# Graph-network kernel, collecting stage: relu on ScalarE and row add on GpSimd in place of one VectorE operation

## The chip, the cores and the metric

The kernel runs on one core of a Trainium2 chip. The metric is the device time of one execution in microseconds (us), as the median over runs. The engines are named as in the profile: PE is TensorE, DVE is VectorE, ACT is ScalarE, POOL is GpSimd, SP is SyncE, which issues DMAs.

## The reference, cut to what matters

Four graph layers run one after the other over 50000 nodes and 50000 edges with 128 features. Each ends in a layer norm over a row. The change lies in the last layer:

```python
srcs = alphas[rels] * srcs_dense[rels, src]        # one message per edge
vrps = vrps.at[dst].add(srcs)                      # summed at the target node
dsts = vfts @ update
vrps = vrps.at[dst].add(dsts[dst])                 # own row x update, once for each incoming edge
x = _layernorm(x + jax.nn.relu(vrps), axis=-1)     # the output
```

## The kernel before, in words

The rows are cut into 98 groups of 512 (4 tiles of 128 rows, G = 4). The stages run one after the other; the last two are `messages()`, which writes the edges' messages in order of their targets, and `collect()`, the collecting stage, in which the change lies.

For a group q, `collect()` does this. SP loads the group's own rows (`xin`) and its messages (`ring`). POOL multiplies the own rows by their count of incoming edges (`xc`, L1572). PE transposes the result (L1587), and ACT copies the transpose out of PSUM (`xT`, L1632). DVE builds selection matrices by comparing target numbers with a row of indices (`sel`, `build_sel`, L454; one comparison of 128x1024, and for the 13 groups that reach into a third message tile a further one of 128x512). PE multiplies selection by messages and adds `xT` times `upd` on top (`window_sums`, L416 and L420, into PSUM tile `sums`). DVE takes the larger of `sums` and zero and adds the own row (`u`, L1652), then takes row statistics (`bn_stats` L469, `bn_aggr` L475, `rv` L479 and L483). ACT takes the root (L1626), DVE the shift (`nm`, L1664), ACT normalizes tile by tile (`yo`, L1621) and issues the store.

The order is written by hand. A function `step(s, m, on)` per engine is run for s = 0, 1, 2, ...; in step s an engine does its parts for the groups that lie a fixed lag behind. `sweep` writes the first 10 steps out, runs a loop whose body holds 8 steps (11 iterations), and writes the last ones out:

```python
COUNT, SEL, TURN, SUM, MIX, STAT, ROOT, SHIFT, NORM, STORE = 0, 1, 1, 2, 3, 4, 5, 6, 7, 8
```

So in step s, DVE does in this order: `sel` of group s-1, `u` of s-3, `bn_stats` of s-4, `nm` of s-6, `bn_aggr`, `rv` and its reciprocal of s-4. ACT does: store of s-8, `yo` of s-7, root of s-5, `xT` of s-1. POOL does `xc` of s. PE does the transposes of s-1 and the sums of s-2. `sums`, `xc`, `xT` have two buffers, `u` and `sel` four. At the head of each loop iteration PE also reads the ring offsets of 8 groups into registers (`windows`, L390). Engines meet by semaphores only: PE's sums of group q wait for the `u` of q-2 (`mix`), for `sel` and `xT` of q; `u` of q waits for the sums of q and for `yo` of q-4.

Of the kernel before, what the change touches and what calls it, by code (L numbers as in the profile page):

```python
# [7 lines left out]
ALU = mybir.AluOpType  # L8
ACT = mybir.ActivationFunctionType
AX = mybir.AxisListType  # L10

P = 128
G = 4
WIN = 3
RING = 8
# [7 lines left out]
def build(nc, x, src, dst, ea1, ea2, etype, eps, W1, b1, W2, b2, gamma, beta,  # L23
          cW1, cb1, cW2, cb2, rel_w, comp, aw1, ab1, aw2, ab2, update, out):
    N, D = x.shape
# [36 lines left out]
    def nth(q, slot, ring, inc=16):  # L62

        return (q - slot) * (inc // ring) + inc

    with ExitStack() as whole:
# [64 lines left out]
        with ExitStack() as ctx:  # L131
            sem, open_block = phase(ctx)
# [1386 lines left out]
        def collect():  # L1519
          with ExitStack() as ctx:  # L1520
            sem, open_block = phase(ctx)

            def sb(name, shape, dt=F32):
                return ctx.enter_context(nc.sbuf_tensor("col_" + name, shape, dt))
# [8 lines left out]
            xT = [sb(f"xT{i}", [P, G * P]) for i in range(2)]  # L1533
            u = [sb(f"u{i}", [P, G, D]) for i in range(4)]
            yo = [sb(f"yo{i}", [P, G, D]) for i in range(2)]
            st = [sb(f"st{i}", [P, G, 6]) for i in range(2)]
            mv = [sb(f"mv{i}", [P, G, 2]) for i in range(4)]
            rv, rs, nm = ([sb(f"{n}{i}", [P, G]) for i in range(k)] for n, k in (("rv", 2), ("rs", 4), ("nm", 2)))
# [5 lines left out]
            msg_in = [sem(f"col_msg_in{i}") for i in range(RING)]  # L1544
            x_in = [sem(f"col_x_in{i}") for i in range(RING)]
            y_out = [sem(f"col_y_out{i}") for i in range(2)]
            passed = sem("col_dve_passed")
            block = open_block()
            COUNT, SEL, TURN, SUM, MIX, STAT, ROOT, SHIFT, NORM, STORE = 0, 1, 1, 2, 3, 4, 5, 6, 7, 8
            LATE = SUM - LAG_HI  # L1550

            @block.sync
# [11 lines left out]
            @block.gpsimd  # L1564
            def _(pool):
                def step(s, m, on):
                    if on(COUNT):
                        q, b, slot = s - COUNT, (m - COUNT) % 2, (m - COUNT) % RING
                        pool.wait_ge(x_in[slot], nth(q, slot, RING))
                        if on(COUNT + 2):  # L1570
                            pool.wait_ge(x_turned, q - 1)
                        nc.gpsimd.tensor_tensor(xc[b][:], xin[:, slot, :, :],  # L1572
                                                cnt[:, bass.ds(q * G, G)].unsqueeze(2).to_broadcast([P, G, D]),
                                                ALU.mult).then_inc(xc_ready, 1)
                sweep(step, COUNT)(pool)

            @block.tensor
            def _(pe):
                kept = []
                def step(s, m, on):  # L1580
                    if on(TURN):
                        q, b = s - TURN, (m - TURN) % 2
                        pe.wait_ge(xc_ready, q + 1)
                        if on(TURN + 2):
                            pe.wait_ge(xT_ready, q - 1)
                        for t in range(G):
                            ins = nc.tensor.transpose(xTp[b][:, t, :], xc[b][:, t, :], ident[:])  # L1587
                        ins.then_inc(x_turned, 1)
                    if on(SUM):
                        q, b = s - SUM, (m - SUM) % 2  # L1590
                        where = windows(q, (m - SUM) % UNROLL, kept)
                        if on(LATE):
                            last = (m - LATE) % RING
                            pe.wait_ge(msg_in[last], nth(s - LATE, last, RING))
                        first_groups(pe, q, msg_in, [16] * LAG_HI)
                        pe.wait_ge(sel_ready, q + 1)
                        pe.wait_ge(xT_ready, q + 1)
                        if on(SUM + 2):
                            pe.wait_ge(mix, q - 1)
                        window_sums(pe, where, sel[(m - SUM) % 4], ring, [sums[b][:, t, :] for t in range(G)], sums_ready,  # L1600
                                    lambda t: (xT[b][:, t * P:(t + 1) * P], upd[:]))
                sweep(step, SUM)(pe)

            @block.scalar
            def _(act):
                def step(s, m, on):
                    if on(STORE):
                        q, b = s - STORE, (m - STORE) % 2
                        act.wait_ge(y_ready, G * (q + 1))
                        if isinstance(q, int) and q == NG - 1:  # L1610
                            act.dma_start(grouped(out, q, FULL * P), yo[b][:, 0:FULL, :]).then_inc(y_out[b], 16)
                            act.dma_start(out[(q * G + FULL) * P:N, :], yo[b][0:REST, FULL, :]).then_inc(y_tail, 16)
                        else:
                            act.dma_start(grouped(out, q), yo[b][:]).then_inc(y_out[b], 16)
                    if on(NORM):
                        q, b, c = s - NORM, (m - NORM) % 2, (m - NORM) % 4
                        act.wait_ge(nm_ready, q + 1)
                        if on(NORM + 2):
                            act.wait_ge(y_out[b], nth(q - 2, b, 2))
                        for t in range(G):  # L1620
                            nc.scalar.activation(yo[b][:, t, :], u[c][:, t, :], ACT.Identity, bias=nm[b][:, t:t + 1],  # L1621
                                                 scale=rs[c][:, t:t + 1]).then_inc(y_ready, 1)
                    if on(ROOT):
                        q, b = s - ROOT, (m - ROOT) % 2
                        act.wait_ge(stat, 10 * (q + 1))
                        nc.scalar.activation(rs[(m - ROOT) % 4][:], rv[b][:], ACT.Sqrt).then_inc(rs_ready, 1)  # L1626
                    if on(TURN):
                        q, b = s - TURN, (m - TURN) % 2
                        act.wait_ge(x_turned, q + 1)
                        if on(TURN + 2):  # L1630
                            act.wait_ge(sums_ready, q - 1)
                        nc.scalar.copy(xT[b][:], xTp[b][:].rearrange("p t d -> p (t d)")).then_inc(xT_ready, 1)  # L1632
                sweep(step, STORE)(act)
                for b in range(2):
                    act.wait_ge(y_out[b], 16 * NG // 2)
                act.wait_ge(y_tail, 16)

            @block.vector
            def _(dve):
                def step(s, m, on):  # L1640
                    if on(SEL):
                        q = s - SEL
                        if on(SEL + 4):
                            dve.wait_ge(sums_ready, q - 3)
                        build_sel(dve, q, sel[(m - SEL) % 4], sel_ready)
                    if on(MIX):
                        q, b, slot = s - MIX, (m - MIX) % 2, (m - MIX) % RING
                        dve.wait_ge(sums_ready, q + 1)
                        dve.wait_ge(x_in[slot], nth(q, slot, RING))
                        if on(MIX + 4):  # L1650
                            dve.wait_ge(y_ready, G * (q - 3))  # L1651
                        nc.vector.scalar_tensor_tensor(out=u[(m - MIX) % 4][:], in0=sums[b][:], scalar=0.0, in1=xin[:, slot, :, :],  # L1652
                                                       op0=ALU.max, op1=ALU.add).then_inc(mix, 1)
                    if on(STAT):
                        q, b = s - STAT, (m - STAT) % 2
                        dve.wait_ge(mix, q + 1)
                        dve.sem_inc(passed, 1)
                        tile_stats(u[(m - STAT) % 4], st[b], stat)
                    if on(SHIFT):
                        q, b, c = s - SHIFT, (m - SHIFT) % 2, (m - SHIFT) % 4  # L1660
                        dve.wait_ge(rs_ready, q + 1)
                        if on(SHIFT + 2):
                            dve.wait_ge(y_ready, G * (q - 1))
                        nc.vector.scalar_tensor_tensor(out=nm[b][:], in0=mv[c][:, :, 0], scalar=-1.0,  # L1664
                                                       in1=rs[c][:], op0=ALU.mult, op1=ALU.mult).then_inc(nm_ready, 1)
                    if on(STAT):
                        q, b, c = s - STAT, (m - STAT) % 2, (m - STAT) % 4
                        merge_stats(dve, q, st[b], mv[c], stat, passed)
                        guard_var(dve, q, mv[c], rv[b], stat)
                    if on(STAT):  # L1670
                        q, b = s - STAT, (m - STAT) % 2
                        invert_var(dve, q, rv[b], stat)
                sweep(step, SHIFT)(dve)

        collect()


# [26 lines left out]
```

## Time and profile before

| | us |
|---|---|
| median of 3 runs | 4020.43 (4016.97 to 4023.38) |
| the profiled execution | 4025.41 |
| its span | 4023.7 |
| PE / DVE / ACT / POOL busy over the span | 3198.8 / 2811.9 / 2421.6 / 2804.5 |
| collecting stage: first transpose on PE to the end of the span | 3610.4 to 4023.7 |
| mean granted TensorE clock | 0.919 |

The collecting stage is the last tenth of the span. Its 98 groups pass at about 4 us each. Busy shares over the whole span mix stages with other limits, so only windows of this stage are read in what follows. The name of a tile carries the stage's prefix `col_`.

### The profile page before, as it was taken

The numbers are of one execution on the slowest core, as the hardware profiler recorded it, in microseconds if no ns is written. First come the engines' busy times: TensorE is split into PE (matmuls) and PEld (weight loads), VectorE is DVE, ScalarE is ACT, GpSimd is POOL, SyncE is SP. The second block draws the span as 40 slices with busy tenths as digits, with TensorE's granted clock in tenths as the row PEclk, the third lists the DMA queues.
The fourth block names the chain that finished last, engine by engine and source line by source line (L and its number), as shares of the span: only waits on it lengthen the run. The fifth ranks groups of instructions, "written<-read, shape, count | busy, mean of one in ns | idle before, by whom it ended". The sixth has DMA issues, their size and how long they took to land. (4 is left out here: it accounts for less than half of the span.)

```text
span 4023.7 us, 96949 instructions
## 1 busy us (share of the span) xinstructions
PE 3198.8 (79%) x19081; PEld 2524.3 (63%) x19082; DVE 2811.9 (70%) x10005; ACT 2421.6 (60%) x7362; POOL 2804.5 (70%) x2512
## 2 busy tenths in 40 slices
PE   0988888867999995666664666666999999979887
PEld 0877777756888884666664666663444444438886
DVE  3789889883444334666674766674888888879998
ACT  0566666664666664666664666664666666645555
POOL 3888777727777756888875887885888888842321
PEclk9999999988999997887887878887999999989999
DMA  1233333324444435666653444442222222236664
GB/s 53 79 102 107 99 106 103 97 66 129 134 132 132 132 97 147 180 184 179 174 152 97 140 133 136 137 123 65 63 63 63 63 63 63 63 82 187 201 195 142
DMA packets 741386, 469.11 MB, mean 117 GB/s; under 512 B 53348, under 2 KB 709519, under 8 KB 741103
## 3 DMA queue, kind: packets, MB, share of 16 engines
q1 hardware_dynamic: 419246, 207.71, 18.2%
q0 software_dynamic: 63296, 129.40, 11.6%
q10 hardware_dynamic: 258560, 128.39, 11.1%
q8 instruction: 158, 2.59, 0.3%
q14 instruction: 126, 1.02, 0.1%
HBM read 311.03 MB, written 154.25 MB: 116 GB/s over the span
## 5 line engine op out<-in xcount | busy, mean ns | idle before, releaser
L416 PE MATMUL gcn_sums<-gcn_ring,gcn_sel 128*128 x3344 | 543.1, 307 | 272.2 <-DMA gcn_ring<-yz_t,gcn_idx 124.7
L1395 PE MATMUL msg_rel<-msg_relw,msg_xsT 128*128 128x512 f32 x1568 | 725.5, 606 | 16.5 <-DVE msg_odd L1495 16.4
L416 PEld LDWEIGHTS gcn_sums<-gcn_ring,gcn_sel 128*128 128x128 f32 x3344 | 486.8, 217 | 295.2 <-issue 291.6
L1440 ACT ACTIVATE msg_parts<-msg_rel,msg_coef 128x128 f32<-128x128 f32 x1568 | 447.0, 368 | 307.7 <-PE msg_rel L1395 307.7
L1395 PEld LDWEIGHTS msg_rel<-msg_relw,msg_xsT 128*128 128x128 f32 x1568 | 282.5, 190 | 383.2 <-issue 235.5
L416 PE MATMUL appnp_sums<-appnp_ring,appnp_sel 128*128 x1672 | 328.4, 331 | 222.8 <-DMA appnp_ring<-y_t,appnp_idx 81.5
L454 DVE TENSOR_TENSOR gcn_sel<-dst_win,iota_row 128x1024 f32<-128x1024 f32 (+1 forms) x222 | 255.1, 1158 | 342.6 <-PE gcn_sums L416 332.6
L385 POOL DMA_INDIRECT gin_ring<-in_x,gin_idx x352 | 410.4, 1166 | 103.3 <-issue 90.2
L385 POOL DMA_INDIRECT msg_xs<-x_t,msg_sidx x352 | 407.0, 1156 | 94.6 <-issue 94.6
L385 POOL DMA_INDIRECT gcn_ring<-yz_t,gcn_idx x352 | 397.6, 1129 | 101.1 <-issue 88.9
L385 POOL DMA_INDIRECT appnp_ring<-y_t,appnp_idx x352 | 395.5, 1123 | 101.0 <-issue 90.4
L385 POOL DMA_INDIRECT gcn_ring<-y_t,gcn_idx x352 | 371.8, 1056 | 105.6 <-issue 102.3
L416 PEld LDWEIGHTS appnp_sums<-appnp_ring,appnp_sel 128*128 128x128 f32 x1672 | 281.1, 235 | 242.9 <-issue 240.5
L1572 POOL TENSOR_TENSOR col_xc<-col_xin,cnt 128x512 f32<-128x512 f32 x98 | 113.2, 1155 | 285.8 <-PE col_xTp L1587 269.5
L416 PE MATMUL col_sums<-col_ring,col_sel 128*128 x1672 | 269.4, 287 | 47.0 <-issue 38.9
L416 PEld LDWEIGHTS col_sums<-col_ring,col_sel 128*128 128x128 f32 x1672 | 229.1, 196 | 61.1 <-issue 59.2
L1621 ACT ACTIVATE col_yo<-col_u,col_nm,col_rs 128x128 f32<-128x128 f32 x392 | 161.5, 482 | 161.4 <-DVE col_nm L1664 160.9
L1343 POOL TENSOR_TENSOR msg_parts<-msg_parts 128x1024 f32<-128x1024 f32 x98 | 231.7, 2365 | 28.1 <-ACT msg_parts L1440 26.0
L416 PE MATMUL gin_sums<-gin_ring,gin_sel 128*128 x1672 | 210.5, 279 | 38.7 <-DMA gin_ring<-in_x,src_idx 33.7
L1491 DVE TENSOR_SCALAR msg_even<-msg_rel,msg_coef 128x128 f32<-128x128 f32 x392 | 133.6, 341 | 152.5 <-PE msg_rel L1395 152.5
L710 PE MATMUL gin_zTp<-ident,gin_agg 128*128 128x128 f32 x784 | 168.8, 299 | 86.1 <-ACT gin_agg L794 53.1
L1170 ACT ACTIVATE gcn_v<-gcn_sums,gcn_dscale 128x128 f32<-128x128 f32 x392 | 110.9, 364 | 207.1 <-PE gcn_sums L420 202.3
(223 smaller groups left out, 8501.9 us busy)
## 6 DMA issues: line engine op xcount, KB each, us to landing
y_t<-gin_yo ACTq DMA_DIRECT2D x98, 256.0 KB
gcn_yin<-y_t SPq DMA_DIRECT2D x98, 256.0 KB, 3.0
yz_t<-gcn_yo ACTq DMA_DIRECT2D x98, 256.0 KB, 2.4
gcn_yin<-yz_t SPq DMA_DIRECT2D x98, 256.0 KB, 3.1
gcn_rin<-y_t SPq DMA_DIRECT2D x98, 256.0 KB, 4.0
y_t<-gcn_yo ACTq DMA_DIRECT2D x98, 256.0 KB
appnp_yin<-y_t SPq DMA_DIRECT2D x98, 256.0 KB, 2.9
x_t<-appnp_yo ACTq DMA_DIRECT2D x98, 256.0 KB
```

The costliest lines, as they stand in the source:

```text
L385: nc.gpsimd.indirect_dma_start(out=tabs[0][:, m * G + t, 0:D], out_offset=None, in_=tabs[1][:, :], in_offset=bass.IndirectOffsetOnAxis(ap= ...
L416: ins = nc.tensor.matmul(sums[t], sel[:, i * G + t, :], rows[:, bass.ds(((where[t] + i) & last) * (D + 1), sums[t].shape[-1])], start=(i = ...
L454: return nc.vector.tensor_tensor(sel[:, first:first + n, :], dst_win[:, bass.ds(q * (G * WIN) + first, n)].unsqueeze(2).to_broadcast([P, n ...
L710: nc.tensor.matmul(to, agg[b][:, t, 0:D], ident[:], start=True, stop=False)
L1170: nc.scalar.activation(v[b][:, t, :], sums[b][:, t, :], ACT.Copy, scale=dscale[:, bass.ds(q * G + t, 1)]).then_inc(v_ready, 1)
L1343: nc.gpsimd.tensor_tensor(half, half, parts[w][:, 2:4, :, :], ALU.add).then_inc(rested, 1)
L1395: ins = nc.tensor.matmul(rel[t % 2][:, h * B // 2:(h + 1) * B // 2, :].rearrange("p b d -> p (b d)"), xsT[:, c, t * P:(t + 1) * P], relw[: ...
L1440: nc.scalar.activation(parts[c][:, i - DV, t, :], rel[t % 2][:, i, :], ACT.Copy, scale=coef[:, c, t, i:i + 1]).then_inc(scaled, 1)
L1491: ins = nc.vector.tensor_scalar(to, rel[t % 2][:, i, :], coef[:, c, t, i:i + 1], None, ALU.mult)
L1572: nc.gpsimd.tensor_tensor(xc[b][:], xin[:, slot, :, :], cnt[:, bass.ds(q * G, G)].unsqueeze(2).to_broadcast([P, G, D]), ALU.mult).then_inc ...
L1621: nc.scalar.activation(yo[b][:, t, :], u[c][:, t, :], ACT.Identity, bias=nm[b][:, t:t + 1], scale=rs[c][:, t:t + 1]).then_inc(y_ready, 1)
```

## The change

The one DVE operation `u = max(sums, 0) + xin` becomes two: ACT writes `rl = relu(sums)` from PSUM to a new tile in SBUF with two buffers, and POOL adds `xin` to it. Each has its own place in the steps, so every later part moves one step back.

```diff
+            rl = [sb(f"rl{i}", [P, G, D]) for i in range(2)]
...
-            COUNT, SEL, TURN, SUM, MIX, STAT, ROOT, SHIFT, NORM, STORE = 0, 1, 1, 2, 3, 4, 5, 6, 7, 8
+            COUNT, SEL, TURN, SUM, RELU, MIX, STAT, ROOT, SHIFT, NORM, STORE = 0, 1, 1, 2, 3, 4, 5, 6, 7, 8, 9
...
@@ gpsimd, behind xc in the step
+                    if on(MIX):
+                        q, b, slot = s - MIX, (m - MIX) % 2, (m - MIX) % RING
+                        pool.wait_ge(rl_ready, q + 1)
+                        if on(MIX + 4):
+                            pool.wait_ge(y_ready, G * (q - 3))
+                        nc.gpsimd.tensor_tensor(u[(m - MIX) % 4][:], rl[b][:], xin[:, slot, :, :],
+                                                ALU.add).then_inc(mix, 1)
-                sweep(step, COUNT)(pool)
+                sweep(step, MIX)(pool)
@@ tensor, ahead of the sums
-                            pe.wait_ge(mix, q - 1)
+                            pe.wait_ge(rl_ready, q - 1)
@@ scalar, behind xT in the step
+                    if on(RELU):
+                        q, b = s - RELU, (m - RELU) % 2
+                        act.wait_ge(sums_ready, q + 1)
+                        if on(RELU + 2):
+                            act.wait_ge(mix, q - 1)
+                        nc.scalar.activation(rl[b][:], sums[b][:], ACT.Relu).then_inc(rl_ready, 1)
@@ vector, behind sel in the step
-                    if on(MIX):
-                        q, b, slot = s - MIX, (m - MIX) % 2, (m - MIX) % RING
-                        dve.wait_ge(sums_ready, q + 1)
-                        dve.wait_ge(x_in[slot], nth(q, slot, RING))
-                        if on(MIX + 4):
-                            dve.wait_ge(y_ready, G * (q - 3))
-                        nc.vector.scalar_tensor_tensor(out=u[(m - MIX) % 4][:], in0=sums[b][:], scalar=0.0, in1=xin[:, slot, :, :],
-                                                       op0=ALU.max, op1=ALU.add).then_inc(mix, 1)
```

## Rows read from the trace of the kernel before

**Rows 1.** Busy time in two windows of the collecting stage (start:end, length, each engine).

```profile
3760.00:3820.00 60.00, 52.67 (x445) 51.13 (x444) 57.25 (x211) 33.37 (x91) 18.93 (x16) 0.97 0.69 200
3820.00:3880.00 60.00, 51.43 (x417) 48.82 (x416) 57.10 (x209) 33.03 (x90) 16.56 (x15) 0.97 0.67 193
```

**Rows 2.** Timeline of DVE, one step (start us, us, engine, line, operation).

```profile
3911.68 1.23 DVE L454 TENSOR_TENSOR col_sel<-dst_win,iota_row 128x1024 f32<-128x1024 f32 x1
3912.83 0.69 DVE L1652 SCALAR_TENSOR_TENSOR col_u<-col_sums,col_xin 128x512 f32<-128x512 f32 x1
...
3913.44 0.86 DVE L469 BATCH_NORM_STATS2 col_st<-col_u 128x6 f32<-128x128 f32 x4
3914.22 0.15 DVE L1664 SCALAR_TENSOR_TENSOR col_nm<-col_mv,col_rs 128x4 f32<-128x4 f32 x1
...
3914.87 0.17 DVE L479 TENSOR_SCALAR col_rv<-col_mv 128x4 f32<-128x4 f32 x1
...
3915.21 1.22 DVE L454 TENSOR_TENSOR col_sel<-dst_win,iota_row 128x1024 f32<-128x1024 f32 x1
```

**Rows 3.** Groups of DVE instructions, kept by shape, 3610 to 4024.

```profile
L454 DVE TENSOR_TENSOR col_sel<-dst_win,iota_row 128x1024 f32<-128x1024 f32 x95 | 124.2, 1307 | 4.4 <-issue 4.3
...
L1664 DVE SCALAR_TENSOR_TENSOR col_nm<-col_mv,col_rs 128x4 f32<-128x4 f32 x98 | 36.6, 373 | 1.2 <-ACT col_rs L1626 1.2
L479 DVE TENSOR_SCALAR col_rv<-col_mv 128x4 f32<-128x4 f32 x98 | 19.9, 203 | 3.4
...
L454 DVE TENSOR_TENSOR col_sel<-dst_win,iota_row 128x512 f32<-128x512 f32 x13 | 12.3, 943 | 0.0
```

**Rows 4.** Timeline of PE, transposes that open a step.

```profile
3708.58 0.60 PE L1587 MATMUL col_xTp<-ident,col_xc 128*128 128x128 f32 x4
...
3714.26 0.60 PE L1587 MATMUL col_xTp<-ident,col_xc 128*128 128x128 f32 x4
...
3717.37 0.60 PE L1587 MATMUL col_xTp<-ident,col_xc 128*128 128x128 f32 x4
...
3721.32 0.60 PE L1587 MATMUL col_xTp<-ident,col_xc 128*128 128x128 f32 x4
...
3999.66 0.60 PE L1587 MATMUL col_xTp<-ident,col_xc 128*128 128x128 f32 x4
```

**Rows 5.** Timelines of POOL and DVE where their operations meet.

```profile
3897.94 1.04 POOL L1572 TENSOR_TENSOR col_xc<-col_xin,cnt 128x512 f32<-128x512 f32 x1 [2.98 <-PE col_xTp L1587]
...
3898.18 0.82 DVE L1664 SCALAR_TENSOR_TENSOR col_nm<-col_mv,col_rs 128x4 f32<-128x4 f32 x1
...
3918.75 1.23 DVE L454 TENSOR_TENSOR col_sel<-dst_win,iota_row 128x1024 f32<-128x1024 f32 x1
...
3919.10 1.78 POOL L1572 TENSOR_TENSOR col_xc<-col_xin,cnt 128x512 f32<-128x512 f32 x1 [1.77 <-PE col_xTp L1587]
```

**Rows 6.** Instructions of single lines (count: shortest/median/longest in ns, first and last start).

```profile
L1652 DVE SCALAR_TENSOR_TENSOR col_u<-col_sums,col_xin x98: 676/690/693, 3619.2 to 4009.3; 128x512 f32<-128x512 f32 x98
...
L1572 POOL TENSOR_TENSOR col_xc<-col_xin,cnt x98: 1038/1039/2025, 3608.5 to 3992.6; 128x512 f32<-128x512 f32 x98
...
L693 POOL TENSOR_TENSOR gin_xb<-gin_xin,b2r x98: 1257/1277/1610, 108.0 to 849.1; 128x512 f32<-128x512 f32 x98
...
L1632 ACT COPY col_xT<-col_xTp x98: 558/563/587, 3611.5 to 4002.2; 128x512 f32<-128x512 f32 x98
...
L755 ACT ACTIVATE gin_hT<-gin_hTp,b1c x98: 687/687/688, 108.0 to 871.9; 128x512 f32<-128x512 f32 x98
...
L1626 ACT ACT_TABLE_LOAD  x1: 1283/1283/1283, 3623.3 to 3623.3; - x1
```

**Rows 7.** Timeline of the stage's end.

```profile
4007.51 1.65 ACT L1621 ACTIVATE col_yo<-col_u,col_nm,col_rs 128x128 f32<-128x128 f32 x4 [1.61 <-DVE col_nm L1664]
...
4009.30 0.69 DVE L1652 SCALAR_TENSOR_TENSOR col_u<-col_sums,col_xin 128x512 f32<-128x512 f32 x1 [0.93 <-ACT col_yo L1621]
...
4015.18 1.65 ACT L1621 ACTIVATE col_yo<-col_u,col_nm,col_rs 128x128 f32<-128x128 f32 x4 [0.42 <-DVE col_nm L1664]
...
4017.33 1.65 ACT L1621 ACTIVATE col_yo<-col_u,col_nm,col_rs 128x128 f32<-128x128 f32 x4 [0.51 <-DMA out<-col_yo]
```

More of the change, by code:

```diff
@@ L1546, in collect @@
             y_out = [sem(f"col_y_out{i}") for i in range(2)]
-            passed = sem("col_dve_passed")
+            passed, rl_ready = sem("col_dve_passed"), sem("col_rl_ready")
             block = open_block()
-            COUNT, SEL, TURN, SUM, MIX, STAT, ROOT, SHIFT, NORM, STORE = 0, 1, 1, 2, 3, 4, 5, 6, 7, 8
+            COUNT, SEL, TURN, SUM, RELU, MIX, STAT, ROOT, SHIFT, NORM, STORE = 0, 1, 1, 2, 3, 4, 5, 6, 7, 8, 9
             LATE = SUM - LAG_HI
```

## The prediction

> **What bounds the kernel now.** Only the collecting stage changes, so I began with busy time by window there, not with the page's shares. DVE is busy 57.1 to 57.3 us of each 60, PE 51 to 53, ACT 33, POOL 17 to 19 [rows 1]. The reader is to see an engine at 95% with a second one close behind it: shortening DVE's work can only pay until PE is the bound.
>
> Next the timeline, for what one step costs each engine. On DVE a step in which nothing is in the way goes from one `sel` to the next in 3915.21 - 3911.68 = 3.53 us; of this `u` takes 3913.44 - 3912.83 = 0.61 [rows 2]. On PE a step that waits for nobody takes 3717.37 - 3714.26 = 3.11 us, the next one, in which PE's sums wait for `mix`, 3.95 [rows 4]. Between 3721.32 and 3999.66 I count 30 steps of about 3.8 to 4.1 us that have no third message tile in them: PE loses some 0.85 us in each, 25 us in all. The loop body holds 8 steps, and the nine iterations between 3708.58 and 3999.66 take (3999.66 - 3708.58) / 9 = 32.34 us each [rows 4].
>
> Both engines' own sums over an iteration can be set beside that. PE: the step that crosses the head of the loop, where the offsets are read, takes 3714.26 - 3708.58 = 5.68 us at the least [rows 4] and 6.81 as the mean of its nine values; seven more at 3.12 are 21.8; the third message tile adds 0.9 us to 13 groups of 98, 0.95 per iteration. Sum 29.6 us. DVE: 8 x 3.53 = 28.2; the 128x512 comparison, 0.68 us undisturbed, for 13 of 98 groups, 0.7; and a third part, which the next paragraph explains, 3.0. Sum 31.9 of the 32.34 measured. DVE is the bound, PE 2.7 us behind.
>
> The third part is blocking. `nm` is a 128x4 operation of 0.15 us [rows 2], but its mean is 0.373 [rows 3]: when POOL's `xc` runs, it takes 0.82 [rows 5]. And where DVE's `sel` came first, `xc` takes 1.78 us in place of 1.04 [rows 5]. They exclude each other. `xc` keeps DVE out for about (3898.18 + 0.67) - 3897.94 = 0.9 us, `sel` keeps POOL out for (3919.10 + 0.74) - 3918.75 = 1.09 us. Over the stage DVE loses 98 x (0.373 - 0.148) = 22 us in `nm`, 95 x (1.307 - 1.225) = 7.8 in the large `sel`, 3.5 in the small one, 98 x (0.203 - 0.170) = 3.2 in `rv` [rows 3], 36.6 us together: 0.37 us per group, or 41% of each hold of 0.9 us. `u`, however, is never lengthened: 676 to 693 ns over all 98 [rows 6]. So the change takes from DVE an operation that POOL can't block, and gives POOL one that can block three others.
>
> The Trainium skill (SBUF — State Buffer, "Who interferes with whom") says that VectorE and GpSimd share a port pair, given to one instruction for all its length, and that a VectorE instruction with two SBUF inputs contends with a GpSimd one that reads SBUF while one with a single SBUF input does not. By that rule `sel` and `nm` are blocked and `u`, whose first input is in PSUM, is not; the trace agrees, with 0.15 against 0.82 us for `nm` and at most 0.693 for `u`.
>
> **The change part by part.** Removed: 98 `u` on DVE, 0.61 us of each step. The undisturbed step falls to 2.92 us.
>
> Added on ACT: 98 Relus of 128x512 out of PSUM. Not in the trace in this form; the nearest rows are the copy of the same shape, 0.563, and a Relu with a bias operand, 0.687 [rows 6]. I take 0.56. ACT's step is `yo` and root at 1.65 + 0.1, `xT` 0.56, now 0.56 more, 2.9 us. It was at 33 of 60 us [rows 1], so this costs nothing while a step takes over 2.9 us; below that, ACT would be next.
>
> Added on POOL: 98 additions of 128x512 with two SBUF inputs. Bounds: 1.04 us, as `xc`, and 1.28, as the addition in the first layer [rows 6]. I take 1.26, with a hold of 1.12 (less the same 0.14 as `xc`). POOL's own sum, 2.3 us per step, is no bound; what it blocks is.
>
> The Trainium skill (GPSIMD Engine Reference, "Engine selection") speaks against this: a two-input elementwise operation is about 2x slower on GpSimd than on VectorE. By it the addition would be an estimated 2 x 0.69 = 1.38 us, and its hold 0.12 us longer than mine.
>
> What blocking does to DVE: POOL's holds are now 0.9 + 1.12 = 2.02 us per step. A DVE step has two free stretches that matter: 0.85 us from the release of `sel` to `nm`, and some 0.5 us from `nm` to `rv` [rows 2]. At best one addition sits in the first (waits to 1.12, costs 0.27) and one `xc` in the second (costs about 0.38): 2.92 + 0.65 = 3.57 us. At the rate that the trace has, 41% of a hold, it costs 0.83: 3.75. Both one behind the other ahead of `nm`: 2.92 + 2.02 + 0.14 - 0.85 = 4.23. I take 3.75, since only this end rests on a measured rate. An iteration is then 8 x 3.75 + 0.7 = 30.7 us, still above PE's 29.6. Gain 32.34 - 30.7 = 1.64 us, in nine iterations 14.8. In the steps before 3708 I count none: the iteration there took 30.2 us and was PE's own already.
>
> Waits. PE now waits for `rl` of q-2 in place of `u`: ACT can deliver it 1.1 us after a transpose, so it is earlier and costs nothing. Behind it PE still waits for `sel` (DVE) and `xT` (ACT). POOL's addition waits for `yo` of q-4 as DVE did; behind it on POOL stands `xc` of the next step. `xc` is needed by a transpose more than a step later, so this delay is covered by about 3 us; what it changes is that `xc` then follows the addition directly. On ACT, Relu waits for the addition two groups before, with `yo` queued behind it; slack over a step. SP's load of own rows waits for `mix`, about one step later than before, four steps ahead of its use: no cost. The message load queued behind it goes on waiting longest for the sums.
>
> The lag: every group is finished one step later. In the run-out `yo` follows `yo` at 2.15 us (4015.18 to 4017.33), and at 3.35 where `u` waits for `yo` [rows 7]; that last loop now spans two steps, so it no longer binds. Where five `yo` (the first at 4007.51, PE ending about 4007.0) stand behind PE's last sum now, six will, with a Relu beside the first ones. Six at about 2.5 us are 15.0, against 4018.98 - 4007.0 = 12.0: +3 us, between 0 and +5.
>
> Sum: -14.8 + 3 = -11.8 us. Of the profiled 4025.41 this leaves 4013.6; of the median 4020.43, which is 5.0 us below the profiled execution, 4008.6.
>
> **The rivals.**
>
> *PE alone is the bound.* If POOL's operations fall into the free stretches, DVE needs 8 x 3.57 + 0.7 = 29.3 us, less than PE's 29.6. Gain 2.74 x 9 = 24.7, less 3: 3998.7. For it: once DVE is late, the addition becomes ready (1.9 us behind `nm`) while `sel` holds, and starts exactly at its release, the cheap place. Against it: after each loop head PE runs steps of 3.11 us, in which POOL's two operations come at other times.
>
> *Nothing gained.* The addition costs DVE by blocking what `u` cost in time: 0.61 of a hold of 1.12, 54% in place of 41%. A longer operation overlaps the stretch of 0.85 us less well, which speaks for it. Then only the run-out is left: 4023.4.
>
> *Slower, by convoy on POOL.* The addition waits for `yo` and lets the next `xc` fall due behind it, so that POOL runs both in one piece of 2.3 us ahead of `nm`. The place is each step of the loop; the step takes 4.23, the iteration 34.5: +2.2 x 9 + 3 = +22.8, 4043.2. It decides the sign once it holds in over half the steps, since against 3.57 in the others the mean then passes 3.9, and (32.0 - 0.7) / 8 = 3.9 is where the loop's gain no longer pays the 3 us of the run-out. For it: POOL's order, `xc` directly behind the addition. Against it: `nm`, already waiting at the addition's end, should get in before `xc` is begun.
>
> *Table loads.* If Relu and Sqrt were not in one table, each step would load twice, 2 x 1.283 [rows 6], and ACT's 2.9 become 5.5 us: over 100 us slower. The first layer has both in its steps, and all of the trace has four loads. I give it 2%.
>
> **How the numbers follow.** Forecast 44%, PE alone 17%, nothing gained 22%, convoy 15%, tables 2%. 0.2%, 8 us, is about what a measurement of this kernel can tell from no change: faster is below 4012.4, slower above 4028.5. The forecast's own range, 4003 to 4016 with an exposure between 37% and 46%, lies 37 parts below and 7 within; PE alone is faster; of nothing gained 15 parts are within and 7 slower (a longer run-out, an exposure above 54%). Faster 54%, same 22%, slower 24%. The range from 3996 to 4032 holds the first three and leaves the convoy out.
>
> **What would show it.** Right: undisturbed DVE steps of 2.92 us; DVE busy per group lower although `nm`, `sel` and `rv` grew, their excess from 0.37 to about 0.83 us per group; POOL's addition at 1.2 to 1.3 where undisturbed; iterations of 30.7 us between transposes; fewer PE steps at 3.95; one table load; six `yo` behind the last sum. Wrong: iterations of 32 us or more, or `nm` with means above 0.9 us in front of which both POOL operations stand (convoy), or iterations near 29.6 with every step at 3.11 (PE alone).

## The result and the profile after

The changed kernel took 3996.03 us as the median of 7 runs, the kernel before 4018.16 beside it. The ratio is 0.9939 [0.9921, 0.9958]: faster by 0.61%, and on the median of 4020.43 that is 3995.9 us. Repeated later, it was 0.9947 [0.9927, 0.9968]. The forecast was 4008.6, a gain of 11.8 us. The profiled executions differ by 4025.41 - 4003.28 = 22.1 us, and so do their spans (4023.7 and 4001.6), so all sums below go by these. The direction was right and the size was half of what came; the time lies just outside the range, at its fast end.

I measure the loop as in [rows 4], between the same two transposes, 72 steps or nine iterations apart. First the timeline of PE in the kernel after (start, us, engine, line, operation):

```profile
3709.36 0.60 PE L1595 MATMUL col_xTp<-ident,col_xc 128*128 128x128 f32 x4
...
3714.74 0.60 PE L1595 MATMUL col_xTp<-ident,col_xc 128*128 128x128 f32 x4
...
3717.86 0.60 PE L1595 MATMUL col_xTp<-ident,col_xc 128*128 128x128 f32 x4
...
3977.34 0.60 PE L1595 MATMUL col_xTp<-ident,col_xc 128*128 128x128 f32 x4
```

An iteration takes (3977.34 - 3709.36) / 9 = 29.78 us; it was 32.34. That is 2.56 x 9 = 23.1 us. Ahead of the loop nothing moved (from the first transpose to the 26th 98.51 us, before 98.20), and from the last transpose to the end of the span it is 24.26 us, before 24.04. The whole gain is in the nine iterations.

The same two windows as in [rows 1], of the kernel after (start:end, length, then busy time with the number of instructions for PE, PE's weight loads, DVE, ACT and POOL, then PE's granted clock, the DMA share and GB/s):

```profile
3760.00:3820.00 60.00, 54.57 (x473) 53.09 (x471) 57.87 (x215) 43.77 (x113) 45.66 (x34) 1.00 0.74 214
3820.00:3880.00 60.00, 54.33 (x450) 53.57 (x450) 57.93 (x208) 43.37 (x113) 43.69 (x33) 0.94 0.72 209
```

DVE, the third engine, lost an operation of 0.61 us per step and is busier than before: 57.9 of 60 us. POOL, the fifth, has 44 to 46 in place of 17 to 19. What DVE waits for inside the loop, 3712 to 3975 (us in total, times, longest):

```profile
DVE col_sel L454 <- issue: 3.4, 8, 0.4
```

That is its only wait in this stretch: 0.42 us once in an iteration, at the head of DVE's own loop, and never for another engine. The groups of instructions by shape, 3585 to 4002, show what fills DVE (busy us, mean ns | idle before); they answer to [rows 3]:

```profile
L454 DVE TENSOR_TENSOR col_sel<-dst_win,iota_row 128x1024 f32<-128x1024 f32 x98 | 124.3, 1270 | 22.6 <-PE col_sums L420 9.4 <-PEq L92 8.0 <-issue 4.2
...
L479 DVE TENSOR_SCALAR col_rv<-col_mv 128x4 f32<-128x4 f32 x98 | 57.7, 588 | 3.5 <-DVE col_mv L475 0.2
L1670 DVE SCALAR_TENSOR_TENSOR col_nm<-col_mv,col_rs 128x4 f32<-128x4 f32 x98 | 40.9, 417 | 1.0 <-ACT col_rs L1634 1.0
...
L454 DVE TENSOR_TENSOR col_sel<-dst_win,iota_row 128x512 f32<-128x512 f32 x13 | 19.8, 1524 | 0.3 <-issue 0.3
```

`nm` grew little (0.373 to 0.417 us); `rv`, a 128x4 operation, almost threefold (0.203 to 0.588). Over the undisturbed 0.148, 0.170, 1.225 and 0.68 us of the prediction the excess is 98 x 0.269 + 98 x 0.418 + 98 x 0.045 + 13 x 0.844 = 82.7 us, 0.84 per group. So DVE's busy time is blocked time to a good part, and its total is where the forecast put it. The parts are not those of [rows 3]: half of the excess is now in `rv`, which had 0.03 us of it.

Now one step. The timeline of DVE and POOL together, kernel after; it answers to [rows 2]:

```profile
3851.39 1.23 DVE L454 TENSOR_TENSOR col_sel<-dst_win,iota_row 128x1024 f32<-128x1024 f32 x1
3852.07 1.68 POOL L1581 TENSOR_TENSOR col_u<-col_rl,col_xin 128x512 f32<-128x512 f32 x1 [0.87 <-ACT col_yo L1629]
...
3853.33 0.45 DVE L1670 SCALAR_TENSOR_TENSOR col_nm<-col_mv,col_rs 128x4 f32<-128x4 f32 x1
3853.70 0.37 DVE L475 BATCH_NORM_AGGREGATE col_mv<-col_st 128x2 f32<-128x6 f32 x4
3853.72 1.03 POOL L1573 TENSOR_TENSOR col_xc<-col_xin,cnt 128x512 f32<-128x512 f32 x1
3854.10 0.68 DVE L479 TENSOR_SCALAR col_rv<-col_mv 128x4 f32<-128x4 f32 x1
3854.81 0.18 DVE L483 RECIPROCAL col_rv<-col_rv 128x4 f32<-128x4 f32 x1
3854.95 1.22 DVE L454 TENSOR_TENSOR col_sel<-dst_win,iota_row 128x1024 f32<-128x1024 f32 x1
```

Read it in this order. POOL's addition becomes ready at 3852.07, while `sel` holds, and begins in earnest when `sel` ends: 1.68 us in place of 1.27. It keeps out `nm`, which ends with it. `xc` stands directly behind the addition, begins as `nm` gets in, and is not lengthened (1.03 us); it keeps out `rv`, 0.68 us in place of 0.17. The step is 3854.95 - 3851.39 = 3.56 us.

### The profile page after: what moved, and what is told of

The parts are those of the page before. It is cut to its first block and busy times, and to the rows that moved or that the text cites. A ratio compares the mean times of both kernels' runs of the same rounds, so it can differ in the third digit from the quotient of the medians.

```text
span 4001.6 us, 97096 instructions
## 1 busy us (share of the span) xinstructions
PE 3184.8 (80%) x19081; PEld 2517.7 (63%) x19082; DVE 2793.4 (70%) x9907; ACT 2475.2 (62%) x7460; POOL 2957.6 (74%) x2610
## 5 line engine op out<-in xcount | busy, mean ns | idle before, releaser
L1170 ACT ACTIVATE appnp_v<-appnp_sums,appnp_dscale 128x128 f32<-128x128 f32 x392 | 111.5, 367 | 208.3 <-PE appnp_sums L420 198.8
L1581 POOL TENSOR_TENSOR col_u<-col_rl,col_xin 128x512 f32<-128x512 f32 x98 | 163.2, 1666 | 95.8 <-ACT col_yo L1629 94.1
```

The source lines that it names most:

```text
L1170: nc.scalar.activation(v[b][:, t, :], sums[b][:, t, :], ACT.Copy, scale=dscale[:, bass.ds(q * G + t, 1)]).then_inc(v_ready, 1)
L1581: nc.gpsimd.tensor_tensor(u[(m - MIX) % 4][:], rl[b][:], xin[:, slot, :, :], ALU.add).then_inc(mix, 1)
```

## What the experiments told apart

My theory after the result: DVE is still what bounds, POOL's two operations have settled where they cost least (3.56 us a step), and PE's floor of 29.6 us, which the result almost touches, was not the limit. The rival: PE bounds now, at 29.8. A second question is which half of the change pays: that PE is released by ACT (`rl`) and not by DVE (`u`), or that DVE is relieved. Iterations are measured as above in every run; the kernels of one group ran on one chip beside the kernel before. First group: the change again, and its parts.

> The changed kernel again, beside the runs below on one chip. Theory A (the gain is the work taken from DVE, and POOL's two holds settle in the stretches where they cost least): nine loop iterations of 29.6 to 29.9 us between transposes, 20 to 26 us below the kernel before. Theory B (the gain is PE's earlier release: it waits for the Relu in place of the finished row sum) and theory C (the gain is the additional step of lag) expect the same of this run.

Measured 0.9947 [0.9927, 0.9968], iteration 30.02 us (I had expected at most 29.9), last transpose to end 24.3. The result holds.

**The addition on DVE.** Relu on ACT, the early release and the lag stay; the addition stands on DVE behind `sel`.

```diff
-                sweep(step, MIX)(pool)
+                sweep(step, COUNT)(pool)
...
+                    if on(MIX):
+                        dve.wait_ge(rl_ready, q + 1)
...
+                        nc.vector.tensor_tensor(u[(m - MIX) % 4][:], rl[b][:], xin[:, slot, :, :],
+                                                ALU.add).then_inc(mix, 1)
```

> ACT takes the Relu as in the changed kernel, PE waits for the Relu, every lag is the changed kernel's, but DVE adds the rows. Theory A: DVE keeps some 0.6 us of work per step, which POOL's xc can now block as well, so iterations of 32.3 to 33.5 us and a time 0 to 10 us above the kernel before. Theories B and C: PE has its early release and the lag, iterations below 30.5 us and a gain of over 15 us.

Measured 1.0037 [1.0020, 1.0054], iteration 32.89 us: Relu, release and lag, with the addition left on DVE, are slower than the kernel before. The groups of DVE show one more term, its `u`:

```profile
L1659 DVE TENSOR_TENSOR col_u<-col_rl,col_xin 128x512 f32<-128x512 f32 x98 | 74.1, 756 | 17.5 <-ACT col_rl L1639 10.5 <-ACT col_yo L1622 5.7 <-issue 0.2
```

0.756 us in the mean against at most 0.693 for any `u` of [rows 6]; the longest takes 1.518. With both inputs in SBUF POOL can now block it, so this run keeps DVE's work and adds a little to it. And here the run-out of the lag does appear, 27.9 us in place of 24.0. Its timeline on DVE:

```profile
4012.93 0.69 DVE L1659 TENSOR_TENSOR col_u<-col_rl,col_xin 128x512 f32<-128x512 f32 x1 [0.93 <-ACT col_yo L1622]
...
4016.28 0.69 DVE L1659 TENSOR_TENSOR col_u<-col_rl,col_xin 128x512 f32<-128x512 f32 x1 [0.93 <-ACT col_yo L1622]
```

`u` waits for `yo`, and the next `yo` for the `nm` that stands behind `u` in DVE's queue: 3.35 us a round, because one step of DVE holds both.

**Four PSUM buffers for the sums**, in the kernel before. PE then waits for `u` of four groups ago: an early release and nothing else.

```diff
-                        if on(SUM + 2):
-                            pe.wait_ge(mix, q - 1)
+                        if on(SUM + 4):
+                            pe.wait_ge(mix, q - 3)
```

> The kernel before with four PSUM buffers for the sums in place of two, so that PE waits for the row sum of q-4 and no longer of q-2; nothing else. Theory A: DVE is the bound, so PE's stalls only move to the wait for the selection matrices: iterations of 31.8 to 32.4 us, time within 5 us of the kernel before. Theory B: iterations below 30.5 us, a gain of 15 us or more.

Measured 0.9975 [0.9958, 0.9992], iteration 31.69 us. A release alone is worth 0.65 us of an iteration, a little more than I had expected; DVE keeps its 3.53 us of work and stays the bound. In this run `nm`, an operation of DVE that `xc` blocks, has a mean of 0.300 us in place of 0.373, which is 0.58 us over 8 steps. So the release may pay by where `xc` and `nm` meet; that is argued and not tested.

**No addition at all.** ACT writes its Relu straight into `u` (eight buffers), POOL adds nothing. This leaves the residual out of the result.

```diff
-                        nc.scalar.activation(rl[b][:], sums[b][:], ACT.Relu).then_inc(rl_ready, 1)
+                        nc.scalar.activation(u[(m - RELU) % 8][:], sums[b][:], ACT.Relu).then_inc(mix, 1)
```

> The changed kernel without the addition of the own row: ACT writes the Relu straight into the row tile (eight buffers), POOL adds nothing. It leaves out the residual term of the output. Theory A with PE as the bound: POOL's addition costs nothing that shows, so iterations of 29.6 us again and a time within 3 us of the changed kernel. If the addition's blocking still costs time, iterations of 29.0 us or less and a time 5 us or more below the changed kernel.

Measured 0.9911 [0.9889, 0.9934], iteration 28.03 us, 1.8 to 2.0 below the changed kernel. "PE bounds at 29.8" falls here, and with it my expectation of 29.6 us again: PE does the same work in 28.0. The window says who bounds now:

```profile
3760.00:3820.00 60.00, 56.27 (x501) 55.76 (x500) 55.39 (x229) 47.94 (x125) 20.11 (x18) 1.00 0.81 231
```

PE at 56.3 has passed DVE at 55.4. So in the changed kernel POOL's addition still costs at least 1.8 us an iteration, through DVE.

Second group, on another chip. **A second addition on POOL**, ahead of the real one, into a spare buffer:

```diff
+                        if on(MIX + 2):
+                            pool.wait_ge(spared, q - 1)
+                        nc.gpsimd.tensor_tensor(spare[b][:], rl[b][:], xin[:, slot, :, :],
+                                                ALU.add).then_inc(spared, 1)
```

> The changed kernel with the addition on POOL done twice in each step, the first time into a spare tile. POOL then has 1.04 + 2 x 1.26 = 3.6 us of work per step. If POOL and DVE exclude each other, the holds of a step add up to 0.9 + 2 x 1.12 + 1.09 (sel) + 0.2 (nm, rv) = 4.4 us: iterations of 35.5 us or more, the time 45 us or more above the changed kernel. If they only slow each other a little, POOL's 3.6 us per step set the pace: iterations of 30 to 31 us, up to 10 us more.

Measured 1.0128 [1.0105, 1.0151]; by the copies on ACT an iteration takes 36.0 us. The window, and a timeline of POOL and DVE:

```profile
3760.00:3820.00 60.00, 47.67 (x378) 44.70 (x376) 58.37 (x174) 36.70 (x95) 59.13 (x41) 0.96 0.59 174
```

```profile
3853.80 1.26 POOL L1587 TENSOR_TENSOR col_u<-col_rl,col_xin 128x512 f32<-128x512 f32 x1
...
3854.18 0.91 DVE L479 TENSOR_SCALAR col_rv<-col_mv 128x4 f32<-128x4 f32 x1
3855.02 1.04 POOL L1575 TENSOR_TENSOR col_xc<-col_xin,cnt 128x512 f32<-128x512 f32 x1
3855.12 0.18 DVE L483 RECIPROCAL col_rv<-col_rv 128x4 f32<-128x4 f32 x1
...
3855.72 1.42 DVE L454 TENSOR_TENSOR col_sel<-dst_win,iota_row 128x1024 f32<-128x1024 f32 x1 [0.42 <-issue]
3856.02 2.26 POOL L1585 TENSOR_TENSOR col_spare<-col_rl,col_xin 128x512 f32<-128x512 f32 x1
```

POOL reads 59.1 of 60 us and DVE 58.4, and both are right: 2.26 us for an addition that needs 1.27, and 0.91 for an `rv` that needs 0.17, are time in which each waits for the other. Here the addition's hold (1.12), `xc`'s (0.9), a second one of 1.12 and `sel`'s 1.09 make 4.2 us of a step that takes (36.0 - 0.7) / 8 = 4.4. Each DVE operation that can be blocked now meets one of POOL's, and they take turns. The reciprocal shown is not among them: it lies wholly inside `xc` and takes its 0.18 us. The changed kernel's step of 3.56 us is far from such full exclusion.

**PE waits for the sum again.** All of the change, but its new release undone:

```diff
-                            pe.wait_ge(rl_ready, q - 1)
+                            pe.wait_ge(mix, q - 1)
```

> The changed kernel with PE waiting again for the finished row sum of q-2 (mix), as before the change, in place of the Relu. Theory A2 (the earlier release is a needed half of the gain: the row sum is now finished over 2 us later than the Relu, as the addition waits for yo and runs on POOL): iterations of 32 us or more, most of the gain or all of it gone. Theory A1 (only DVE's work counts): iterations of 30.5 us or less, within 6 us of the changed kernel.

Measured 1.0133 [1.0115, 1.0150], iteration 36.0 us by ACT's copies. The timeline:

```profile
3845.63 1.60 POOL L1581 TENSOR_TENSOR col_u<-col_rl,col_xin 128x512 f32<-128x512 f32 x1 [1.43 <-ACT col_yo L1629]
...
3847.84 0.80 PE L416 MATMUL col_sums<-col_ring,col_sel 128*128 x4 [1.81 <-POOL col_u L1581]
```

PE waits for POOL and no engine is full: DVE is busy 44 to 46 of 60 us. One line of the diff is worth 1.9% of the time. This does not show that relief of DVE pays nothing without an early release. On POOL the sum is finished late: in this run 2.9 to 3.9 us behind its Relu in the loop, since it waits for `yo` and takes 1.27 us. From the end of PE's sums to the end of `u` at least 3.6 us pass here, in the loop of the kernel before 0.9. So the early release is what makes this move pay. By itself (four sums) it is worth 0.25%; what relief of DVE is worth by itself, without the move, the kernel before without `rv` shows below.

**Offsets read every second step**, in the changed kernel; I suspected the head of the loop, where PE reads the offsets of eight steps.

```diff
-                        where = windows(q, (m - SUM) % UNROLL, kept)
+                        where = windows(q, (m - SUM) % UNROLL, kept, 2)
```

> The changed kernel with the ring offsets read into PE's registers for two groups at a time, four times per iteration, in place of eight groups once. If the head of the loop on PE is what bounds the changed kernel, the reads hide behind queued matmuls: iterations of 28 to 28.8 us, 8 us or more gained over the changed kernel. If DVE with POOL's blocking (8 x 3.57 + 0.7 = 29.3 us) is the bound, iterations stay within 29.3 to 30 us and the gain below 5 us.

Measured 0.9941 [0.9921, 0.9962], iteration 29.54 us: no different from the change itself. By itself this does not tell whether the head costs nothing or the split costs as much as it saves; the third group does.

**Without `rv`.** The timeline above blames `rv` for 0.5 us a step. In this kernel ACT adds the epsilon as the bias of its root, and DVE inverts the root, ahead of the statistics. So two things change: `rv`'s TENSOR_SCALAR is gone, and the reciprocal stands at another place of the step.

```diff
-                        nc.scalar.activation(rs[(m - ROOT) % 4][:], rv[b][:], ACT.Sqrt).then_inc(rs_ready, 1)
+                        nc.scalar.activation(sd[(m - ROOT) % 4][:], mv[(m - ROOT) % 4][:, :, 1], ACT.Sqrt,
+                                             bias=epst[:, 0:1]).then_inc(rs_ready, 1)
...
+                        nc.vector.reciprocal(rs[c][:], sd[c][:]).then_inc(inv, 1)
...
-                        guard_var(dve, q, mv[c], rv[b], stat)
...
-                        invert_var(dve, q, rv[b], stat)
```

> The changed kernel without rv's addition on DVE: ACT takes the root of variance plus eps (eps as its bias), DVE then the reciprocal of the root ahead of bn_stats. DVE loses a 0.17 us operation of each step and the place in which POOL's xc blocks it for 0.5 us. If DVE with the blocking is the bound of the changed kernel: iterations of 28.0 to 29.0 us, 7 to 15 us below the changed kernel. If PE is the bound: within 3 us of it.

Measured 0.9893 [0.9870, 0.9916], iteration 28.01 us: as fast as without any addition. The window of this kernel, and one line's instructions of it (count: shortest/median/longest in ns), with the same view of the changed kernel's `rv` behind them:

```profile
3760.00:3820.00 60.00, 56.34 (x502) 55.83 (x501) 52.03 (x208) 49.47 (x124) 52.31 (x36) 1.00 0.80 227
```

```profile
L1670 DVE RECIPROCAL col_rs<-col_sd x98: 137/167/179, 3621.6 to 3962.4; 128x4 f32<-128x4 f32 x98
```

```profile
L479 DVE TENSOR_SCALAR col_rv<-col_mv x98: 169/680/1025, 3626.7 to 3991.2; 128x4 f32<-128x4 f32 x98
```

DVE fell to 52, PE leads with 56.3: here PE is the bound, 28.0 us an iteration. What is gone is not the blocking as such: `sel` is now the one that waits, with a mean of 1.615 us in place of 1.270, but with PE as the bound that costs nothing that shows. And a reciprocal of 128x4 never exceeds 0.179 us, although 86 of the 98 lie wholly inside an operation of POOL, where the TENSOR_SCALAR of the same size went up to 1.025.

The Trainium skill (SBUF — State Buffer, "Who interferes with whom") explains this by form and not by size: beside operations with two SBUF inputs, `tensor_scalar` can enter a mode that takes both port pairs, and then contends with GpSimd though it has one SBUF input. The trace agrees for `rv`, with a median of 0.680 us against 0.17. The mode itself no run here shows. The prediction gave the rule for a single SBUF input without this exception, and so counted `rv` as blocked by the trace alone.

Third group, on a third chip.

> e8_no_rv again beside the others: iterations of 28.0 us, 1.0% to 1.1% below the kernel before, the lowest of all.

Measured 0.9916 [0.9890, 0.9942], iteration 28.04 us. By the two ratios that is 3977 and 3987 us on the median of 4020.43. I had expected 1.0% to 1.1% and the lowest time of all; it was 0.84%. Its iterations are the shortest of the kernels that compute the full result, but its ratio's interval overlaps those of the next two kernels.

**The kernel before without `rv`**, the same edit and nothing of the change:

> The kernel before (u on DVE, POOL without an addition, PE waiting for the row sum) with rv's addition moved to ACT as in e8_no_rv. DVE's undisturbed step falls from 3.53 to about 3.33 us, and xc has one place less in which it can block. If relief of DVE pays by itself: iterations of 30.0 to 31.2 us, 10 to 20 us below the kernel before. If it pays only together with PE's earlier release: iterations of 31.7 us or more, under 6 us gained.

Measured 0.9933 [0.9913, 0.9953], iteration 29.05 us: 3.3 us less than before, 0.41 a step, for an operation that takes 0.20 us of DVE's step, and 27 us of the median where I had expected 10 to 20. Relief of DVE pays by itself, without any earlier release. The rest is blocking that went, as far as the means tell. Three groups of DVE:

```profile
L454 DVE TENSOR_TENSOR col_sel<-dst_win,iota_row 128x1024 f32<-128x1024 f32 x98 | 122.2, 1249 | 3.1 <-issue 2.7 <-PE col_sums L420 0.3
...
L1657 DVE SCALAR_TENSOR_TENSOR col_u<-col_sums,col_xin 128x512 f32<-128x512 f32 x98 | 67.6, 690 | 46.7 <-PE col_sums L420 30.0 <-ACT col_yo L1624 14.0 <-issue 0.2
...
L1673 DVE SCALAR_TENSOR_TENSOR col_nm<-col_mv,col_rs 128x4 f32<-128x4 f32 x98 | 16.7, 170 | 0.1
```

`nm` is 0.170 us, in [rows 3] 0.373, with the same `xc` on POOL as often. The timeline of POOL and DVE says why:

```profile
3825.79 1.04 POOL L1574 TENSOR_TENSOR col_xc<-col_xin,cnt 128x512 f32<-128x512 f32 x1 [2.73 <-PE col_xTp L1589]
3825.80 0.69 DVE L1657 SCALAR_TENSOR_TENSOR col_u<-col_sums,col_xin 128x512 f32<-128x512 f32 x1 [0.32 <-ACT col_yo L1624]
...
3827.25 0.15 DVE L1673 SCALAR_TENSOR_TENSOR col_nm<-col_mv,col_rs 128x4 f32<-128x4 f32 x1
```

In this step `xc` falls beside `u`, which it cannot block, and is gone when `nm` comes. The part of a hold that DVE pays is no rate that goes with the pair of engines; it is where the two stand in the step.

**The same with four sums** (both edits shown above):

> e7_before_no_rv with four PSUM buffers for the sums, so that PE is released early without any work on POOL. DVE 8 x (3.33 + 0.25) + 0.7 = 29.3 us: iterations of 28.8 to 30.0 us, 20 to 30 us below the kernel before. Above e8_no_rv, whose DVE step is shorter by u's 0.61 us.

Measured 0.9922 [0.9898, 0.9946], iteration 28.91 us. With `rv` gone the early release alone brings 0.1 us, where it brought 0.65: it pays where DVE is late, and little where it is not.

**Without `rv`, offsets every second step**, where PE is the bound and the head of the loop must show:

> e8_no_rv with the ring offsets read for two groups at a time. In e8_no_rv PE runs steps of 3.12 us and loses some 2.1 us at the head of each iteration: it is the bound. If the split hides the reads, iterations of 26.5 to 27.5 us and over 5 us gained. If each of the four reads opens a gap of 0.6 to 1.0 us, as the steps of e6_split_loads look, they add up to 2.8 us: iterations of 28.0 to 28.8 us, nothing gained.

Measured 0.9934 [0.9912, 0.9957], iteration 29.75 us, 1.7 more than without the split. The timeline of PE, two reads of one iteration:

```profile
3776.29 0.82 PE L416 MATMUL col_sums<-col_ring,col_sel 128*128 x4 [1.30 <-ACT col_rl L1650]
...
3783.55 0.81 PE L416 MATMUL col_sums<-col_ring,col_sel 128*128 x4 [0.66 <-ACT col_xT L1644]
```

A step with a read takes 0.4 to 1.7 us more than the 3.12 of the others, four times in an iteration (third message tiles taken off), and every pause of PE over 0.3 us stands in such a step. In the kernel without the split the one step with a read takes 2.1 to 2.8 us more (3.9 once, at a lower clock). Both branches of my expectation, 26.5 to 27.5 and 28.0 to 28.8 us, were too low: one read for eight steps is the cheaper way. And the test with the split in the changed kernel hid a cost as well as a gain, so I take nothing from it on the head.

## Why the prediction went wrong

*DVE is the bound, PE is close behind.* Right before and after. That PE would be in the way at 29.6 was wrong by 1.6: it needs 28.0 (no addition, no `rv`). The term that was mis-sized above all is the head of the loop, 6.81 us as the mean of nine. In the kernel without `rv` the mean is 5.53 and five of nine heads take 5.2 to 5.3 us. The 6.81 held longer pauses of PE (2.2 to 2.8 us against 1.7 to 2.4) and four heads at a lower clock (last section), and I used it as PE's own work. It did not change the forecast, only the rival built on it.

*Undisturbed step 2.92 us.* Right: no step of the changed kernel's loop is shown undisturbed, but 3.56 - 0.65 of blocking in the step shown, counted below, is 2.91.

*Relu 0.56, addition 1.26 us, one table load.* Right within 0.04: the Relu's mean is 0.595, the addition's shortest 1.262, and there is one load. ACT has 16 us of 60 left.

*What blocking costs.* This step failed. I had two numbers, 0.65 us for the best placing and 0.83 by the rate of 41% of a hold, and took the second since it was measured. The excess of the durations came as forecast, 0.84 us per group against 0.83, though not in the operations in which the rate had been measured; that the totals agree is in part luck. But excess is not lost time, and the place was the best one. Two more lines of the undisturbed step of [rows 2]:

```profile
3914.45 0.38 DVE L475 BATCH_NORM_AGGREGATE col_mv<-col_st 128x2 f32<-128x6 f32 x4
...
3915.07 0.18 DVE L483 RECIPROCAL col_rv<-col_rv 128x4 f32<-128x4 f32 x1
```

In the step shown `nm` lasts 0.30 us longer than in [rows 2], yet the operation behind it starts only 3853.70 - 3853.33 = 0.37 us after it, in [rows 2] 0.23: 0.14 lost. From `rv` to the next start it is 3854.81 - 3854.10 = 0.71, in [rows 2] 0.20: 0.51 lost. Together 0.65, the figure of the best placing, 0.27 + 0.38, with the parts split otherwise. I had the reason in hand, under the rival "PE alone": the addition becomes ready while `sel` holds and starts at its release. The argument against it, that PE's fast steps behind a head would shift POOL's work, was not borne out: DVE's steps settle at 3.55 to 3.56 us within a few. That is 0.19 less than 3.75 in each step, 1.5 us an iteration.

*A term that the sum had not.* 8 x 3.56 + 0.7 = 29.2 us, and the iteration is 29.78. Once in each, DVE's step takes 4.01 us, as 0.42 us pass at the head of its own loop:

```profile
3858.96 1.22 DVE L454 TENSOR_TENSOR col_sel<-dst_win,iota_row 128x1024 f32<-128x1024 f32 x1 [0.42 <-issue]
```

The kernel before has the same gap. It is about what the prediction's own check, 31.9 of the 32.34 us measured, left over. The 0.6 us between, most of them from this step, hid a part of the first error: what remains is 30.7 - 29.78 = 0.92 us, and nine times 0.92 is 8.3 us of the error.

*The run-out.* +3 was forecast and 24.26 - 24.04 = +0.2 came, another 2.8 us. The timeline of ACT at the end, kernel after, answers to [rows 7]:

```profile
3983.40 1.65 ACT L1629 ACTIVATE col_yo<-col_u,col_nm,col_rs 128x128 f32<-128x128 f32 x4
...
3986.51 1.65 ACT L1629 ACTIVATE col_yo<-col_u,col_nm,col_rs 128x128 f32<-128x128 f32 x4 [0.88 <-DVE col_nm L1670]
...
3995.14 1.65 ACT L1629 ACTIVATE col_yo<-col_u,col_nm,col_rs 128x128 f32<-128x128 f32 x4 [0.51 <-DMA out<-col_yo]
```

PE's last sum ends near 3984.6. Five `yo` follow, the first at 3986.51 and the last ending at 3996.79, 12.2 us later (12.0 before). I had counted a sixth for the lag; it was over at 3983.40 + 1.65 = 3985.05, half a microsecond behind that sum, as ACT had kept up. With the addition on DVE the same lag cost 3.9 us: there the term was real, since `u` stood in one queue with what `yo` waits for.

Sum: -11.8 - 8.3 - 2.8 = -22.9, against -22.1 of the two spans.

*The rivals.* "PE alone is the bound" gave 3998.7, nearest to the time, by a placing that was right and a bound that was not; that it came so near is luck. "Nothing gained" and the convoy did not come. Even with the second addition no two POOL operations run ahead of `nm`: the two engines take turns, as the prediction's argument against the convoy said, and that kernel is 1.3% above the one before. In the signs to look for, "iterations near 29.6 with every step at 3.11" named PE wrongly: the steps are 3.11 and DVE still bounds, since with four `sel` buffers DVE works ahead while PE reads offsets. DVE waits for no engine, and PE waits only in at most the last three steps of an iteration (3.2 to 3.6 us) and at the head.

What stays open: why the kernel before without `rv` stops at 29.05 and 28.91 us where the changed one without it reaches 28.0. PE is busy 55.3 to 55.9 of 60 in the first two, so it is nearly the bound. The trace names a wait for the last microsecond, and no run takes it out: in both, DVE's `u` stands for ACT's `yo`, here in the first one's loop, 3692 to 3952 (us in total, times, longest):

```profile
DVE col_u L1657 <- ACT col_yo L1624: 9.9, 34, 0.5
```

That is 1.1 us an iteration, in the round of `u`, `nm` and `yo` that also sets the pace of the run-out. Another 7.2 us of DVE's waits in that stretch are for PE's sums. The changed kernel has no such wait on DVE.

## What to carry to other kernels

Where two engines exclude each other, the growth of the durations tells that they meet, and only the distance from start to start tells what it costs; read that distance in one step with and one without the meeting. Do not carry a share of blocking from one schedule to another: find what makes the second engine's operation ready, and place both in the new step. Ask of every move what it makes late: a result that a third engine waits for needs another release. Before an operation is moved off the full engine, look for a small one there that the other engine can block: taking 0.2 us of `rv` out of the kernel before, and moving its reciprocal, gained as much (0.67%) as moving 0.61 us of work (0.61%), and both together 0.8 to 1.1%.

## What the runs showed of the hardware

- A 128x4 TENSOR_SCALAR with its one input in SBUF is blocked by POOL (0.17 to at most 1.03 us), a 128x4 RECIPROCAL is not (0.137 to 0.179).
- The clock at PE's heads is no part of the change's gain. In the changed kernel the steps across a head take 5.2 to 6.2 us at five heads and 7.3 to 7.9 at four. One stretch of each kind, behind the wait, in the windows of the kernel after (PE, PEld, DVE, ACT, POOL busy, then PE's granted clock):

```profile
3740.70:3745.20 4.50, 4.50 (x25) 4.48 (x26) 4.40 (x19) 1.96 (x6) 3.72 (x3) 0.62 0.76 221
...
3889.47:3892.34 2.87, 2.87 (x25) 2.85 (x26) 2.77 (x14) 1.66 (x5) 2.40 (x2) 1.00 0.63 184
```

The same 25 matmul records take 4.50 us at a mean clock of 0.62, most of it at the lower of the two levels (1.2 GHz), and 2.87 at full clock (2.4 GHz). Ahead of the slow one PE had stood for 2.75 us, ahead of the other for 2.61, so the length of the pause does not tell them apart. The kernel before has four such heads too, of 7.4 to 7.9 us, and the mean granted clock over the nine iterations is 0.98 in both. In the kernel without `rv` one head of nine is over 6 us (6.99); with the offsets read every second step in the changed kernel none is, the clock is full throughout, and the iteration is still 29.54 us. How much of the gain without `rv` is clock, no run separates.
